# Feed-forward products of a post-norm decoder layer, divided by rows of the array into halves and quarters

## The diff under test

`feed(t)` divides each product of 128 rows into 2 products of 64 rows, or, for tiles 2 and 3, into 4 of 32 rows. Each part accumulates over the same 12 steps in a PSUM bank of its own: `ps_f` and `ps_w`. VectorE adds the banks to `x2` one after another, through `z`, so that a tile has 2 or 4 additions instead of 1. Before and after a tile in quarters `feed` waits for the additions of the tile just before it, not the one before that, and the last tile is in the wait as well.

```diff
+        def row_groups(t):
+            return 4 if t in (2, 3) else 2
+
         def fed(t):
-            return ps_f[t % 2] if t < TILES - 1 else ps_y[t % 2 - 1]
+            if row_groups(t) == 4:
+                return [ps_f[0], ps_f[1], ps_w[0], ps_w[1]]
+            return [ps_f[t % 2] if t < TILES - 1 else ps_y[t % 2 - 1], ps_w[t % 2]]
...
                 pe.wait_ge(t_hi, t + 1)
                 pe.wait_ge(t_lo, t + 1)
                 pe.wait_ge(w_lo, C)
-                if t >= 2 and t < TILES - 1:
+                if t >= 1 and 4 in (row_groups(t), row_groups(t - 1)):
+                    pe.wait_ge(z_done, nth[(t - 1, 1)] + 1)
+                elif t >= 2:
                     pe.wait_ge(z_done, nth[(t - 2, 1)] + 1)
+                rows = P // row_groups(t)
                 i = 0
                 for c in range(C):
                     for a, m in PARTS:
-                        mm = pe.matmul(fed(t), x2t[t % 2][:, a, c * P:(c + 1) * P], ws[:, m, c, :], start=i == 0,
-                                       stop=i == 3 * C - 1)
+                        for r, bank in enumerate(fed(t)):
+                            at = slice(r * rows, (r + 1) * rows)
+                            mm = pe.matmul(bank, x2t[t % 2][at, a, c * P:(c + 1) * P], ws[at, m, c, :], start=i == 0,
+                                           stop=i == 3 * C - 1)
                         i += 1
                 mm.then_inc(f_full, 1)
...
+            def parts_before(t):
+                return sum(row_groups(u) - 1 for u in range(t))
+
...
                     if t >= 2:
                         dve.wait_ge(out_done[t % 2], 16 * (t // 2))
-                    dve.tensor_tensor(z[:, t % 2, :], fed(t), x2[:, t % 3, :], ALU.add).then_inc(z_done, 1)
+                    so_far = x2[:, t % 3, :]
+                    for r, bank in enumerate(fed(t)):
+                        if r:
+                            dve.wait_ge(part_done, parts_before(t) + r)
+                        s = dve.tensor_tensor(z[:, t % 2, :], bank, so_far, ALU.add)
+                        s.then_inc(part_done if r < row_groups(t) - 1 else z_done, 1)
+                        so_far = z[:, t % 2, :]
```

More of the change, by code:

```diff
@@ L1029, in cross_attention @@
         names = ("lw_in bias_in lb_done w_full w_sum w_hi w_lo wo_hi wo_lo y_in y_hi y_lo y_full turned t_hi t_lo "
-                 "f_full z_done stat_done mean_done eps_done std_done rstd_done normed biased").split()
+                 "f_full z_done stat_done mean_done eps_done std_done rstd_done normed biased part_done").split()
         (lw_in, bias_in, lb_done, w_full, w_sum, w_hi, w_lo, wo_hi, wo_lo, y_in, y_hi, y_lo, y_full, turned, t_hi,
-         t_lo, f_full, z_done, stat_done, mean_done, eps_done, std_done, rstd_done, normed, biased) = (
+         t_lo, f_full, z_done, stat_done, mean_done, eps_done, std_done, rstd_done, normed, biased,
+         part_done) = (
             sem(f"c_{n}").sem for n in names)
```

## What the kernel has to compute

```python
def _layernorm(x, axis=-1, eps=1e-05):
    m = jnp.mean(x, axis=axis, keepdims=True)
    v = jnp.var(x, axis=axis, keepdims=True)
    return (x - m) / jnp.sqrt(v + eps)

def _L0_ffn_ref(x, lora_A, lora_B, W, bias, lora_weights):   # x: 4 x 256 x 512, W: 512 x 512, rank 16, 8 adapters
    h = jnp.einsum('bsd,nrd->nbsr', x, lora_A)
    coef = (SCALE * lora_weights)[:, None, None]
    lora_out = jnp.einsum('nbsr,nor->bso', h, lora_B * coef)
    base = jnp.einsum('bsd,od->bso', x, W) + bias
    return base + lora_out

x = _layernorm(x + _L0_attn_ref(x, L0_attn_w_qkv, L0_attn_w_o), axis=-1)
x = _layernorm(x + _L0_xattn_ref(x, ctx_4096, L0_xattn_Wq, L0_xattn_Wk, L0_xattn_Wv, L0_xattn_Wo), axis=-1)
x = _layernorm(x + _L0_ffn_ref(x, L0_ffn_lora_A, L0_ffn_lora_B, L0_ffn_W, L0_ffn_bias, L0_ffn_lora_weights), axis=-1)
```

## Baseline

| what | value |
|---|---|
| time, median of 3 runs | 1886.23 us |
| span of the profiled execution | 1883.0 us |
| TensorE busy, whole span | 1851.2 us (98%) |
| VectorE busy, whole span | 1239.0 us (66%) |
| granted TensorE clock, 1700 to 1860 us | 1.00 of full speed |
| granted TensorE clock, 1860 to 1883 us | 0.99 |
| TensorE, VectorE and ScalarE busy, last 23 us | 16.19, 13.63 and 2.21 us |

### Its profile

How to read it: one execution, slowest core, us unless ns; L and a number is a source line. 1 busy time by engine, 2 the same in 40 slices (tenths; PEclk the granted TensorE clock), 3 DMA queues, 4 the chain that set the end, 5 groups by cost and what they waited for, 6 DMA issues and landing times.

```text
span 1883.0 us, 28063 instructions
## 1 busy us (share of the span) xinstructions
PE 1851.2 (98%) x9384; PEld 1523.3 (81%) x9384; DVE 1239.0 (66%) x2239; ACT 1169.3 (62%) x2056; POOL 707.8 (38%) x720
## 2 busy tenths in 40 slices
PE   7999999999999999999999999999999999999998
PEld 5888888888888788977779877789777798777786
DVE  5766656666666721578865688755788747788555
ACT  6666656666566633477775577774677764777621
POOL 5666757677576531202213012113012130123431
PEclk8999999999999999999999999999999999999999
DMA  4010101001010244200001100113001114000220
GB/s 175 29 29 29 45 11 56 28 28 39 17 56 13 87 180 166 68 5 17 21 25 51 43 9 13 29 27 84 5 5 28 29 51 163 10 18 14 87 88 29
DMA packets 59585, 89.85 MB, mean 48 GB/s; under 512 B 7254, under 2 KB 42454, under 8 KB 58720
## 3 DMA queue, kind: packets, MB, share of 16 engines
q1 hardware_dynamic: 59488, 88.57, 15.0%
HBM read 67.52 MB, written 21.03 MB: 47 GB/s over the span
## 4 chain that ended last, share of the span: by engine, by line
PE 56%; DVE 3%; ACT 1%; issue 1%; DMA 0%; SPq 0%; ACTq 0%; POOLq 0%
PE b_o_ps L1279 16%; PE b_s L1266 16%; PE b_s L1221 7%; PE b_s L1217 6%; PE b_m L1237 5%; PE b_m L1302 4%; DVE b_pr L1102 2%; PE b_s L1323 1%; DVE b_mx L1491 1%; ACT b_pf L1402 0%; ACT b_pr L1096 0%; PE b_x L1248 0%; DMA a_hid<-x_t 0%; PE b_x L1311 0%; PE b_s L1336 0%
## 5 line engine op out<-in xcount | busy, mean ns | idle before, releaser
L1279 PE MATMUL b_o_ps<-b_pr,b_v 128*97 128x512 f32 (+1 forms) x1440 | 376.1, 395 | 3.9 <-DVE b_pr L1102 3.0
L1266 PE MATMUL b_s<-b_q,b_kt 97*128 97x512 f32 (+1 forms) x1440 | 375.1, 394 | 0.0
L1102 DVE TENSOR_TENSOR b_pr<-b_pf,b_pr 128x1024 fp32r<-128x1024 f32 (+1 forms) x256 | 318.3, 1243 | 68.1 <-ACT b_pr L1096 68.1
L1491 DVE TENSOR_REDUCE b_mx<-b_m 128x1 f32<-128x1024 f32 (+1 forms) x256 | 286.7, 1120 | 110.7 <-PE b_m L1237 110.3
L1402 ACT ACTIVATE b_pf<-b_s 128x1024 f32<-128x1024 f32 (+1 forms) x256 | 247.7, 968 | 122.0 <-PE b_s L1266 121.9
L1279 PEld LDWEIGHTS b_o_ps<-b_pr,b_v 128*97 128x97 f32 (+1 forms) x1440 | 230.9, 162 | 104.6 <-issue 14.5
L1266 PEld LDWEIGHTS b_s<-b_q,b_kt 97*128 97x128 f32 (+1 forms) x1440 | 262.1, 185 | 62.6 <-issue 0.8
L1096 ACT ACTIVATE b_pr<-b_pf 128x1024 fp32r<-128x1024 f32 (+1 forms) x256 | 257.6, 1006 | 47.0 <-PE b_o_ps L1279 43.3
L1616 POOL TENSOR_TENSOR b_y<-b_recs,b_o 96x512 f32<-96x512 f32 x32 | 41.5, 1295 | 639.0 <-ACT b_recs L1429 639.0
L447 PE MATMUL a_ring<-a_xt,w_a 128*128 128x512 f32 x1128 | 278.0, 397 | 0.0
L447 PEld LDWEIGHTS a_ring<-a_xt,w_a 128*128 128x128 f32 x1128 | 208.0, 190 | 40.9
(11 more groups left out here) (129 smaller groups left out, 2670.2 us busy)
## 6 DMA issues: line engine op xcount, KB each, us to landing
hraw<-in_ctx_t SPq DMA_DIRECT2D x92, 128.0 KB, 2.4
raw_a<-in_w_qkv SPq DMA_DIRECT2D x30, 384.0 KB, 3.2
raw_a<-in_w_o SPq DMA_DIRECT2D x32, 256.0 KB, 3.0
queries<-a_q SPq DMA_DIRECT2D x24, 256.0 KB, 2.0
b_qraw<-queries SPq DMA_DIRECT2D x16, 384.0 KB, 3.9
attended<-b_y SPq DMA_DIRECT2D x32, 192.0 KB, 2.1
y_first<-attended SPq DMA_DIRECT2D x4, 1536.0 KB, 7.2
x_t<-a_xt SPq DMA_DIRECT2D x2, 2048.0 KB, 8.0
```

The costliest lines, as they stand in the source:

```text
L1102: dve.tensor_tensor(pr[0:rows, k % 2, LO, 0:n], pf[0:rows, k % 2, 0:n], f(pr[0:rows, k % 2, HI, 0:n]), ALU.subtract).then_inc(p_lo.sem, 1)
L1266: mm = pe.matmul(ps_s[k % 2][0:rows, i * BANK:(i + 1) * BANK], kt[:, kv, a, t0:t0 + rows], q[:, kv % 2, m, hp * BANK:(hp + 1) * BANK], sta ...
L1279: mm = pe.matmul(ps_o[0:HD2 + 1, :], v[0:rows, slot(g // 2), a, t, :], pr[0:rows, k % 2, m, i * BANK:(i + 1) * BANK], start=t == 0 and s = ...
L1491: dve.reduce_max(mx[:, g % 2, t, half:half + 1], ps_m[:, 0:MAXW[half][1]], X).then_inc(mx_made.sem, 1)
```

## Forecast, written ahead of the run

TensorE was taken to bound the feed-forward stage, with VectorE behind it and gapless at the end. Terms 3.5 + 0.7 + 1.8 = 6 us gave 1892.2 us, range 1888.5 to 1900.

## Measured

The edit hardly moved the run time (+0.3%).

The changed kernel takes 1891.37 us (median of 6 runs, 1888.53 to 1892.83), the kernel before 1885.69 us beside it (6 runs, 1883.87 to 1886.89): a ratio of 1.003, 95% interval 1.002 to 1.0041. It is slower by 5.7 us; the interval is 3.8 to 7.7 us.

The account below looks back on a forecast made before the run.

Parts of the forecast that it names:

- divided products stream side by side: Feed-forward groups on TensorE: products on different rows, in banks of their own, stream at once, at best breaking even.
- the forecast's other case: Feed-forward groups: divided products run one after another, six groups growing by 2.8 us and two by 8.3, giving 1920 us.
- quarters are held back by their issue: Two quartered groups: four loads and products need up to 0.44 us against 0.23, adding up to 2.5 us per group.
- tile 2's three further additions delay tile 3's split by 1.4 us: Ahead of tile 3's products, if quarters run quicker: three more VectorE additions of 0.69 us make the split about 1.4 us late.
- entering and leaving the divided array costs 0.7 us in all: Feed-forward groups on TensorE: small costs of entering and leaving the divided array, +0.7 us.
- the tail costs 1.8 us: At the end: VectorE's additions start the last group 1.1 us later, and one more of 0.7 us lies bare.
- The forecast's lower bound: Whole kernel: 1888.5 us if quarters overlap fully and TensorE's earlier delays hide VectorE's, leaving only the tail.
- 3.5 us for quarters and stall: Quartered groups and tile 3's split: the middle taken between quarters held back by issue and VectorE's late split, +3.5 us.

Follow-up runs that it names:

- second series: The unaltered changed kernel timed again beside the kernel before, on another chip: 1891.41 us (8 runs) against 1886.43, ratio 1.0029.
- additions alone: Against the changed kernel, products left whole in one bank, VectorE still making 2 or 4 additions per tile: 1892.48 us, ratio 1.0032 to the kernel before.
- twelve crossings: Against the changed kernel, only products of even steps divided in each group, odd steps whole: 1907.56 us, ratio 1.0103 to the kernel before.

## Review

### Why the forecast came out right, and which of its terms were wrong

The main cause of the slowdown: dividing a product that already fills all 128 rows of TensorE's array removes no streaming time, and each passage between whole and divided products costs TensorE 0.20 us, while each of VectorE's extra additions costs up to 0.7 us wherever VectorE ends a wait. From the first feed-forward product to the end the work grew from 80.31 to 84.13 us. With the division alone (VectorE adding only one bank) it grew to 82.26, so 1.95 us are TensorE's (twelve passages at 0.20 would be 2.4; two groups of whole products, ahead of which TensorE had waited, had taken 2.94 and 3.03 us before as well and lost little more). The remaining 1.9 are the additions: 0.4 ahead of tile 3's products, 0.8 ahead of the last group, 0.7 behind it. The timed slowdown was 5.7 us (1.003, 1.002 to 1.0041); a second series gave 5.0 (1.0029, 1.0018 to 1.0039). The traced 3.8 lies at the lower edge of the first interval, 3.8 to 7.7 us, and inside the second, 3.4 to 7.4.

- **That divided products stream side by side: right.** 24 halves took 2.96 to 3.00 us and 48 quarters 3.00 to 3.04; 12 whole products took 2.74 to 2.80 behind other products and 2.94 to 3.03 where TensorE had waited. Had the parts run one after another, 33 us would have been lost, as the forecast's other case said; nothing of it came. The Trainium skill, "TensorEngine Tiling (Array Packing)", Key Properties, says that tiles operate independently, in loads and products; the trace agrees, with parts in different banks.
- **That quarters are held back by their issue, up to 2.5 us for each quartered group: wrong, by the whole term.** The forecast took 0.11 us for a load and a product from transposes of 128 columns. The 48 quarters' loads spanned 2.64 us and 12 whole products' loads 2.71: four quarters, each with its load, took 0.23 us, under 0.06 us each. The transposes' pitch was no measure of the issue. The Trainium skill, "TensorE: Matmul & The Clock Gate", Measured speedup vs the span model, gives 3.07 times for four quarters of 512 columns. Here four took the 0.23 us of one whole product, an estimated 4 times as fast as four in a row at that pace; the measurement decides.
- **That tile 2's three further additions delay tile 3's split by 1.4 us where TensorE is not itself later: right in kind, mostly hidden.** VectorE's split came 2.0 us later in the stage, but TensorE came to that point 1.0 us later too (35.84 us into the stage instead of 34.81), and there had been 0.7 us of slack: 0.37 us were waited. With the additions alone, where TensorE was on time, 2.01 us were, of which some 0.5 come from a store that freed `z` later in that execution.
- **That entering and leaving the divided array costs 0.7 us in all: too small.** At 12 passages in each group a step took 0.43 us instead of 0.23, 0.20 us for each passage, and the division alone cost 1.95 us. The Trainium skill, "TensorEngine Tiling (Array Packing)", Key Properties, says that a change of the mode drains TensorE; the trace agrees, and shows the load, usually made under the product before it, held back by 0.25 us, and by 0.36 at a single passage.
- **That the tail costs 1.8 us: right.** The stretch behind the start of tile 5's products grew from 13.34 to 15.23 us; with tiles 5 to 7 left whole it was 13.33. The forecast gave all of it to additions; they had 1.5 us (0.78 ahead of the last group, where 1.1 was forecast, and 0.72 behind it), the passages 0.4, as with the division alone. So the size was right and its make-up only in part. The forecast's lower bound, 1888.5 us for the tail alone, is half a microsecond more than its own 1.8 us give, 1888.0.
- **What the forecast left out: the clock.** TensorE waits 2.2 us ahead of the last group instead of 1.5, and in one of two profiled executions of the changed kernel the granted clock then fell from 1.00 to 0.50 of full speed, the lower level of 1.2 GHz; the last group took 4.62 us instead of 3.05. The kernel before showed 1.00 through that group in its one trace. This accounts for 1.5 us in an execution that it strikes; how many it strikes is not known.

So the forecast of +6 us met the measured +5.7 by terms that made up for each other: 3.5 us for quarters and stall where 0.4 was found, 0.7 for passages where 1.95 was, 1.8 for the tail where 1.5 of additions was, and nothing for the clock. These make 3.8 us; that the sum came so near to 5.7 is luck.

What stays open: what fills the gap between 3.8 us in the traces and 5.7 and 5.0 in the medians, if the intervals hide no smaller one, and the share of executions in which the clock falls. Keeping TensorE at work ahead of the last group, with seven products that nobody reads, went with a clock of 1.00 in its one trace and gave a median of 1890.71 us against 1891.41, which the spread of the runs does not tell apart.

### What to carry to other kernels

Parts of products that fill all the array's rows gain nothing, and have to be added up again; whether dividing pays where products leave rows unused was not tried here. Count the passages between whole and divided products (0.20 us each here) and keep divided ones together; look for the places where the engine that adds the parts ends a wait, as at a kernel's tail, for only there do its additions cost. When two engines are both made later, add up their delays at each meeting point, not over the kernel: 1.95 us and 3.54 us alone were 3.8 together (some 0.5 of the 3.54 was a later store).

### What the runs showed of the hardware that was not expected

- Four 32-row parts with a load each take 0.23 us per step, no more than one whole product with its load, at 512 columns: 48 loads spanned 2.64 us, 12 whole ones 2.71.
- A passage between whole and divided products makes the next weight load wait 0.25 us where every step has one, so that a step takes 0.43 us, and 0.36 us at a single one; the following products flow at 0.23 again.
- The granted clock can fall to 0.50 in a kernel in which TensorE is busy for 98% of the span. It did so after waits of 2.2 us and of 1.7 us, in two of the traces; in others it stayed at 1.00 after waits of 2.2 us, of 2.4 us (the additions alone) and of 1.5 us. Which of the two a given execution gets, these runs do not tell.
- The clock also falls outside the last stage. Between 28 and 48 us from the start it does so in every trace (in the kernel before 0.66, 0.50, 0.93 and 0.63 in the four stretches from 28 to 44 us; TensorE had been busy for 2.50 of the 4 us ahead of them). It falls once more near 650 us in five of the eight traces: in the changed kernel's first, with division alone, with additions alone, with twelve crossings and with filling products. There the code is the same in all of them, and TensorE had been busy for 2.6 to 2.8 of the 4 us from 642, as in the three traces without the fall (2.7). In the changed kernel's first trace the clock was 0.78 in 646 to 650 us and 0.79 in 650 to 654, in the kernel before 1.00 in both.
- Behind that fall the same six products start at 656.80 us instead of 655.52, 1.3 us later, so whether an execution has it moves the whole time by a third of what the change added to the last stage. The last stage began anywhere from 1800.2 to 1802.9 us, in part by these falls (the changed kernel's second trace had none near 650 us and still began at 1801.0), which is why the stage had to be measured for itself.
